# Routing of two expert layers: tokens turned and multiplied with the router inside the last attention group, rows scaled on ScalarE

### What does this kernel compute?

```python
h = x + attention(rmsnorm(x, norm1_w), wq, wk, wv, wo)      # 16 heads of 128, 4 key heads
xt = rmsnorm(h, norm2_w)                                    # h / sqrt(mean(h*h) + EPS) * norm2_w
logits = xt @ gate_w                                        # 8 experts
topv, topi = top_k(logits, 2)
probs = softmax(topv)
out = sum over the two chosen e of probs * ((silu(xt @ w1[e]) * (xt @ w3[e])) @ w2[e])
```

### Which lines change?

- The last group's order gets three new steps for each tile t: `hT` (TensorE turns the raw `h`), `hT_out` (ScalarE copies it to SBUF), `gate` (TensorE multiplies it with the router). The router's rows are multiplied once with norm2_w, so these logits lack only the row's 1/rms. The later turning, the copies on VectorE and `gate_logits` are gone.
- 1/rms is taken inside the choice, and scales the gap of the two best logits; ScalarE instead of VectorE scales the rows to be stored.
- The second half of the last tile's output products has its own PSUM bank and no longer waits for the additions of the first half.
- The weights of slot 0, which are expert 0's, are split without waiting for the owners; token and row numbers are worked out ahead of the owners, and the softmax weights after them.
- TensorE runs 14, 18 and 20 products of 512 columns (`spin`), which nothing reads, in three places of the routing.

```diff
+SPINS = (14, 18, 20)
@@ group_order
-            add("PE", ("out", i, k), 0.72, i + 1.3 + 0.2 * k, ("attn_low", i, 0), ("added", i, k - 1), ("out", i - 1, 1),
+            add("PE", ("out", i, k), 0.72, i + 1.3 + 0.2 * k, ("attn_low", i, 0), ("added", i, k - 1) if more or i < NT - 1 else ("added", i - 1, 1), ("out", i - 1, 1),
+        if not more and i == NT - 1:
+            for t in range(NT):
+                at = NT - 1 + (t + 1) / NT
+                add("PE", ("hT", t, 0), 0.22, at, ("added", t, 1), ("exp", NT - 1, REP - 1), ("hT", t - 1, 0), ("hT_out", t - 3, 0))
+                add("ACT", ("hT_out", t, 0), 0.33, at, ("hT", t, 0), ("hT_out", t - 1, 0))
+                add("PE", ("gate", t, 0), 0.25, at, ("hT_out", t, 0), ("gate", t - 1, 0))
+        def out_bank(i, k, order):
+            return 6 + (i + k) % 2 if i == NT - 1 and order is ORDERS[False] else 6 + i % 2
@@ ScalarE, group
+                    if what == "hT_out":
+                        act.wait_ge(S["hT_done"], NT * f + i + 1)
+                        act.activation(hT[:, i].rearrange("p c n -> p (c n)"), ps[:, i % 3, 0:D], ACT.Copy
+                                       ).then_inc(S["hT_out"], 1)
@@ ScalarE, moe
-                    act.wait_ge(S["y_ready"], u0 + (n + 1) * NT // 2)
+                act.wait_ge(S["rstd_ready"], f + 1)
+                for t in range(NT):
+                    act.activation(rows_out[:, t, :], h[:, t, :], ACT.Copy, scale=rstd[:, 0, t:t + 1]).then_inc(S["rows_ready"], 1)
...
+                    act.wait_ge(S["rows_ready"], NT * f + (n + 1) * NT // 2)
                     act.dma_start(rows_tiles[:, half, :], rows_out[:, half, :]).then_inc(S["rows_stored"], 16)
+                act.wait_ge(expert_in[0], 48 * (f + 1))
+                for k in range(2):
+                    split_up(f, 0, k, 0)
                 act.wait_ge(S["gap_ready"], f + 1)
                 act.activation(key[:], key[:], ACT.Exp).then_inc(S["gap_exp"], 1)
+                take_xs(f, 0)
                 act.wait_ge(S["owner_ready"], f + 1)
-                for tau in range(2):
-                    e = expert(f, tau)
-                    for k in range(2):
-                        split_up(f, tau, k, e)
-                take_xs(f, 0)
+                e = expert(f, 1)
+                for k in range(2):
+                    split_up(f, 1, k, e)
@@ VectorE, attention (f == 0)
+                    for c in range(DC):
+                        dve.tensor_scalar(gate[:, c, :], gate[:, c, :], cols[:, c, N2:N2 + 1], None, ALU.mult
+                                          ).then_inc(S["gate_ready"], 1)
@@ VectorE, route
                     if k == 1:
+                        n_std[0] += 1
+                        dve.wait_ge(S["std_ready"], n_std[0])
+                        dve.reciprocal(rstd[:, 0:1, :], std[:, 0:1, :]).then_inc(S["rstd_ready"], 1)
...
-                dve.tensor_tensor(key[:], top[:, 1, :], top[:, 0, :], ALU.subtract).then_inc(S["gap_ready"], 1)
-                dve.wait_ge(S["gap_exp"], f + 1)
-                ...
+                link(dve.tensor_tensor(key[:], top[:, 1, :], top[:, 0, :], ALU.subtract))
+                dve.wait_ge(S["rstd_ready"], f + 1)
+                dve.tensor_tensor(key[:], key[:], rstd[:, 0, :], ALU.mult).then_inc(S["gap_ready"], 1)
...
-                (owner: tiles, cube, ownerf, owner_ready)
                 dve.wait_ge(S["sources_ps"], f + 1)
...
                                          op0=ALU.add, op1=ALU.add).then_inc(S["row_ready"], 1)
+                for k in range(2):
+                    split_up(f, 0, k, 0)
+                (owner: tiles, cube, ownerf, owner_ready)
+                dve.wait_ge(S["gap_exp"], f + 1)
+                (wts: three operations)
@@ VectorE, moe
-                rstds()
-                for t in range(NT):
-                    dve.tensor_scalar(rows_out[:, t, :], h[:, t, :], rstd[:, 0, t:t + 1], None, ALU.mult
-                                      ).then_inc(S["y_ready"], 1)
-                take_turned(N2)
                 route(f)
+                take_xs(f, 0)
                 (split_up of slot 1 alone)
@@ TensorE
+            def spin(n):
+                for _ in range(n):
+                    pe.matmul(ps[:, 4, :], ones16[:], ones16x4, start=True, stop=True)
@@ TensorE, group
+                    if what == "hT":
+                        if i == 0:
+                            pe.wait_ge(S["exp_done"], softmax_n(gg, NT - 1, REP))
+                        pe.wait_ge(S["out_added"], REP * (NT * gg + i + 1))
+                        if i >= 3:
+                            pe.wait_ge(S["hT_out"], NT * f + i - 2)
+                        for c in range(DC):
+                            last = pe.transpose(ps[:, i % 3, c * P:(c + 1) * P],
+                                                h[:, i, c * P:(c + 1) * P], ident)
+                        last.then_inc(S["hT_done"], 1)
+                    if what == "gate":
+                        pe.wait_ge(S["hT_out"], NT * f + i + 1)
+                        for c in range(DC):
+                            last = pe.matmul(ps[:, 3, i * E:(i + 1) * E], hT[:, i, c, :], gate[:, c, :], start=(c == 0), stop=(c == DC - 1))
+                        if i == NT - 1:
+                            last.then_inc(S["logits_ps"], 1)
                     if what == "out":
+                        tail = i == NT - 1 and order is ORDERS[False]
...
+                        elif tail:
+                            pe.wait_ge(S["out_added"], REP * (NT * gg + i))
@@ TensorE, moe
-                for t in range(NT):
-                    turn_token(t, rows_out)
-                    if t:
-                        gate_logits(t - 1)
-                gate_logits(NT - 1)
-                n_turn[0] += 1
+                spin(SPINS[0])
                 pe.wait_ge(S["pick_ready"], f + 1)
...
                 last.then_inc(S["routing_ps"], 1)
+                spin(SPINS[1])
...
                 last.then_inc(S["sources_ps"], 1)
+                spin(SPINS[2])
                 pe.wait_ge(S["owner_ready"], f + 1)
```

More of the change, by code:

```diff
@@ L329, in macaron @@
         ones16 = sb("ones16", [P, P], BF16)
+        ones16x4 = ones16[:].rearrange("p (o n) -> p o n", o=1).broadcast_to([P, 4, P])
         causal = sb("causal", [P, T], BF16)
@@ L357, in macaron @@
             w_in = sb("w_in", [P, DC, REP * HD + HD], c=phase)
+            with ExitStack() as routing_phase:
+                hT = sb("hT", [P, NT, DC, P], c=routing_phase)
             w_qkv = sb("w_qkv", [P, 2, DC, REP * HD + HD], F32R, c=phase)
@@ L441, in macaron @@
             "logits_ps routing_ps pick_ready gap_ready gap_exp marked sources_ps token_ready row_ready "
-            "rstd_ready rows_stored base_ready x_sum "
+            "rows_ready rows_stored base_ready x_sum hT_done hT_out rstd_ready gate_ready "
             "xs_turned xsT_high xsT_ready up_done silu_done hid_ready hid_turned hidT_ready down_done ys_ready "
@@ L479, in macaron @@
         SECOND = group_order(True, opening=True)[0]
-        TURN_OF = [0, 4]
+        TURN_OF = [0, 3]
         class Group:
@@ L598, in _ @@
             moe(0)
-            sp.wait_ge(S["turned"], 3 * NT)
+            sp.wait_ge(S["turned"], 2 * NT)
             sp.dma_start(leftv, a["c_left"]).then_inc(S["left_in"], 16)
@@ L872, in moe @@
                 sqrt()
-                u0 = NT * (TURN_OF[f] + 1)
+                act.wait_ge(S["rstd_ready"], f + 1)
+                for t in range(NT):
+                    act.activation(rows_out[:, t, :], h[:, t, :], ACT.Copy, scale=rstd[:, 0, t:t + 1]).then_inc(S["rows_ready"], 1)
                 for n in range(2):
                     half = slice(n * NT // 2, (n + 1) * NT // 2)
-                    act.wait_ge(S["y_ready"], u0 + (n + 1) * NT // 2)
+                    act.wait_ge(S["rows_ready"], NT * f + (n + 1) * NT // 2)
                     act.dma_start(rows_tiles[:, half, :], rows_out[:, half, :]).then_inc(S["rows_stored"], 16)
+                act.wait_ge(expert_in[0], 48 * (f + 1))
+                for k in range(2):
+                    split_up(f, 0, k, 0)
                 act.wait_ge(S["gap_ready"], f + 1)
                 act.activation(key[:], key[:], ACT.Exp).then_inc(S["gap_exp"], 1)
+                take_xs(f, 0)
                 act.wait_ge(S["owner_ready"], f + 1)
-                for tau in range(2):
-                    e = expert(f, tau)
-                    for k in range(2):
-                        split_up(f, tau, k, e)
-                take_xs(f, 0)
+                e = expert(f, 1)
+                for k in range(2):
+                    split_up(f, 1, k, e)
                 for tau in range(NS):
@@ L938, in rwkv @@
                     place = slice(1 + t * P, 1 + (t + 1) * P)
-                    act.wait_ge(S["xT_ready"], 3 * NT + t + 1)
+                    act.wait_ge(S["xT_ready"], 2 * NT + t + 1)
```

(32 more changed lines are left out.)

### Where does the old version spend its time?

The page is one execution under the profiler, slowest core; times in us unless marked ns, Lnnn a source line. Parts: engine busy times, 40 slices in busy tenths (PEclk is TensorE's granted clock), DMA queues, the critical chain, the costliest instruction groups (busy, mean ns, idle before and its releaser), DMA issues.

```text
span 1300.5 us, 18374 instructions
## 1 busy us (share of the span) xinstructions
PE 1137.3 (87%) x6320; PEld 965.3 (74%) x6320; DVE 962.7 (74%) x2057; ACT 770.1 (59%) x1510; POOL 600.9 (46%) x450
## 2 busy tenths in 40 slices
PE   5899999999997599963398789999999999749994
PEld 4688888888886488851277578888888888638883
DVE  6677887887887677648756768788787788667773
ACT  6666676666664177732453666666666666237772
POOL 4666666657600144522512366665775560014451
PEclk9899999999999599986788899999999999859997
DMA  4100100100108311134100200010000011911113
GB/s 132 38 1 2 37 1 1 38 1 2 49 1 306 110 42 53 49 101 130 53 1 1 69 1 1 1 37 1 12 27 1 1 49 46 326 49 49 50 53 117
DMA packets 48651, 66.27 MB, mean 51 GB/s; under 512 B 5808, under 2 KB 34352, under 8 KB 48432
## 3 DMA queue, kind: packets, MB, share of 16 engines
q1 hardware_dynamic: 42032, 50.94, 11.9%
q0 software_dynamic: 4416, 12.06, 3.1%
q10 hardware_dynamic: 2112, 2.10, 0.5%
HBM read 54.86 MB, written 10.22 MB: 50 GB/s over the span
## 4 chain that ended last, share of the span: by engine, by line
PE 77%; DVE 11%; ACT 5%; POOL 2%; issue 2%; DMA 2%; SPq 0%; ACTq 0%; DVEq 0%; POOLq 0%
PE ps L1423 20%; PE ps L1425 19%; PE ps L1424 19%; PE ps L1493 9%; PE ps L1553 6%; PE ps L1541 2%; POOL probs L723 1%; DVE h L1127 1%; PE ps L1561 1%; PE ps L1395 1%; PE ps L1524 1%; DVE mixT L1357 1%; ACT probs L791 1%; DVE ps L1105 1%; DMA mixT<-y_dram 1%
## 5 line engine op out<-in xcount | busy, mean ns | idle before, releaser
L791 ACT ACTIVATE probs<-ps,negmax 128x128 f32<-128x128 f32 (+7 forms) x256 | 189.6, 741 | 90.2 <-DVE negmax L1105 86.9
L797 ACT ACTIVATE probsT<-ps 128x512 fp32r<-128x512 f32 x288 | 170.2, 597 | 116.7 <-PE ps L1493 115.4
L1111 DVE TENSOR_TENSOR probsT<-ps,probsT 128x512 fp32r<-128x512 f32 x288 | 196.1, 685 | 48.8 <-ACT probsT L797 47.2
L1105 DVE CUSTOM_DVE_ANT_0 ps<-ps,causal 128x128 f32<-128x128 f32 (+7 forms) x256 | 193.2, 761 | 26.0 <-PE ps L1425 24.0
L647 POOL TENSOR_TENSOR crossed<-crossed,rope 128x512 f32<-128x512 f32 x70 | 91.1, 1301 | 195.6 <-ACT crossed L777 195.6
L1493 PE MATMUL ps<-square,probs 128*128 128x128 f32 x1152 | 171.2, 274 | 0.1
L694 POOL DMA_INDIRECT xs<-rows_dram,token_of x46 | 69.7, 1516 | 204.5 <-DVE token_of L1202 177.5
L1493 PEld LDWEIGHTS ps<-square,probs 128*128 128x128 f32 x1152 | 141.0, 140 | 30.4 <-DVE probsT L1111 3.0
L1210 DVE TENSOR_TENSOR parts<-experts,parts 128x1024 fp32r<-128x1024 f32 x92 | 112.3, 1226 | 49.7 <-ACT parts L837 49.2
L1127 DVE SCALAR_TENSOR_TENSOR h<-ps,rowinv,h 128x256 f32<-128x256 f32 x256 | 123.6, 483 | 33.4 <-PE ps L1425 26.3
L1423 PE MATMUL ps<-keysT,queriesT 128*128 128x512 f32 (+4 forms) x384 | 141.9, 370 | 3.2 <-DVE straight L1081 1.4
(11 more groups left out here) (238 smaller groups left out, 2832.1 us busy)
## 6 DMA issues: line engine op xcount, KB each, us to landing
experts<-in_L_ffn_w_dram SPq DMA_DIRECT2D x48, 512.0 KB, 7.6
w_in<-in_L_ffn_wq_dram SPq DMA_DIRECT2D x8, 512.0 KB, 3.9
wo_in<-in_L_ffn_wo_dram SPq DMA_DIRECT2D x8, 512.0 KB, 5.9
rows_dram<-probs ACTq DMA_DIRECT2D x4, 512.0 KB, 8.7
probs<-y_dram SPq DMA_DIRECT2D x8, 256.0 KB, 4.2
mixT<-y_dram SPq DMA_DIRECT2D x8, 256.0 KB, 4.8
probs<-in_L_attn_x_dram SPq DMA_DIRECT2D x2, 512.0 KB, 4.6
w_in<-in_L_ffn_wk_dram SPq DMA_DIRECT2D x8, 128.0 KB, 4.8
```

Of the source, the lines that this page charges most:

```text
L791: act.activation(probs[:, i % 2, k, 0:w], ps[:, 2 * slot_n:2 * slot_n + 2, :].rearrange("p b n -> p (b n)")[:, at:at + w], ACT.Exp, bias=n ...
L797: act.activation(probsT[:, m % 3, 0, :], ps[:, 4 + m % 2, :], ACT.Copy).then_inc(S["probsT_high"], 1)
L1105: dve.tensor_tensor_reduce(out=row, in0=row, in1=causal[:, T - w:T], scale=-1.0, scalar=LARGEST, op0=ALU.add, op1=ALU.min, accum_out=negma ...
L1111: dve.tensor_tensor(probsT[:, m % 3, 1, :], ps[:, 4 + m % 2, :], probsT[:, m % 3, 0, :].bitcast(F32), ALU.subtract).then_inc(S["probsT_low ...
```

### How fast was the old version?

| what | value |
| --- | --- |
| median time of 3 runs | 1303.83 us (1302.98 to 1304.02) |
| the profiled execution's own time, and its span | 1302.31 us, 1300.5 us |
| TensorE (PE) busy | 1137.3 us, 87% |
| VectorE (DVE) busy | 962.7 us, 74% |
| ScalarE (ACT) busy | 770.1 us, 59% |
| chain that ended last, by engine | PE 77%, DVE 11%, ACT 5%, POOL 2% |
| 417.2 to 430.0 us: PE busy, granted clock, GB/s | 10.18 us, 0.50, 381 |
| 430.0 to 439.0 us: PE busy, DVE busy, granted clock | 0.68 us, 7.63 us, 0.50 |
| 441.4 to 449.5 us: PE busy, DVE busy, granted clock | 0.92 us, 6.63 us, 0.50 |

### What did the forecast say?

Around each of two routings one chain is all that runs. Per routing 12 - 3 + 3.5 - 2 = 10.5 us gained, twice 21, shaded to 20, gives 1284 us, 8 in 10 between 1276 and 1293.

### Did it help?

New time over old: 0.9862, so faster.

The changed kernel took 1285.48 us (median of 4, 1284.35 to 1286.81) against 1303.92 us for the kernel before: a ratio of 0.9862, 95% interval 0.9849 to 0.9876, or 18.4 us less.

A forecast was written before the change was run, and what follows sets the result against it.

The forecast's parts named there:

- The way to the logits: From complete h to the copy of the logits: 13.3 us shrink to about 2.2, removing 11 us per routing.
- The last output products without their wait: End of the last group: output products no longer wait for two additions of 0.49 us, 1 us gained per routing.
- The work moved into the last group: Seven tiles' transposes and gate products: 4 us of TensorE, gaps hide about one, 3 us charged per routing.
- Behind the choice: After the choice: up-products begin 1.5 us sooner and twelve take about 2 us less, 3.5 us gained; 2 us lost.
- the first up-product 1.5 us sooner: With tile 0 split during the gather and token numbers before the owners, up-products begin 1.5 us sooner.
- the twelve products 2 us faster: Up-products ran at 0.43 us each, granted clock 0.50; at full clock twelve take about 2 us less.
- the reciprocal and overrunning spins: Behind the choice: the reciprocal and the spin products that overrun cost 0.5 us per routing.
- the row store: Store of the rows, begun later and still taking 8.7 us, holds the gather up by 1.5 us per routing.
- The strongest way to the other side: Clock stays at half, 52 spins hold TensorE about 9.5 us per routing: 1306 us; chance of slower 0.04.
- The sum for a routing: All terms of one routing together: 12 - 3 + 3.5 - 2 = 10.5 us gained.
- shaded off 1 us: Whole kernel: the gain of twice 10.5, 21 us, was lowered to 20 us.

### Why was the prediction right, and the step that was too cheap?

The prediction was 1284 us, 8 in 10 between 1276 and 1293; the changed kernel took 1285.5 us, against 1303.9 before. A routing here is the stretch from the first tile that the last attention group completes to the first hidden tile of the experts; there are two. The main cause: the router's logits no longer wait, behind the last addition into `h`, for 1/rms, for eight scaled rows and for turned rows that VectorE copies tile by tile while TensorE works at half clock (granted 0.50). With only that way put back, and all else of the change kept, the kernel took 1298.4 us and the stretch from `h` to the logits was 13.3 us again. So 12.9 of the 18.4 us are this part's net gain (after what it costs in the group and in the opening), and the other parts brought 4.9 us over the kernel before.

- **The way to the logits.** The prediction said that the 13.3 us shrink to about 2.2. They shrank to 2.0 in the first layer (by 11.4 us), and from 13.2 to 1.6 in the second. Right.
- **The last output products without their wait.** It said 1 us. From the last tile's attention low part to the complete `h` it was 5.0 us before and is 4.0 now. Right.
- **The work moved into the last group.** This is the step that missed: the prediction saw 4 us of turning and router products for seven tiles, let the group's gaps hide one, and charged 3. The group became longer by 3.0 and 3.7 us although the last products had saved 1 us, so the move cost 4.0 and 4.7 us and next to nothing was hidden: TensorE was busy for 74.8 of 75.0 us there. The prediction also never asked whether the place was worth having. With the same steps put behind the group the kernel took 1278.9 us, 6.6 us less than with the steps inside: the group got 3.9 and 4.6 us shorter, and the logits came 4.6 and 4.5 us behind `h` instead of 2.0 and 1.6. About 4 of the 6.6 us lie in the routings; the rest lies where nothing was edited, in stretches that vary by 2 us from profile to profile. In a group where TensorE is the chain, its work was not hidden; behind the group the turning began 1.7 us before the last addition had ended, ran at full clock (0.27 us for a tile's transposes and 0.35 to 0.47 for its router products), and so cost 2.6 and 2.9 us behind `h`, less than inside.
- **Behind the choice.** It said 3.5 us gained (the first up-product 1.5 us sooner, the twelve products 2 us faster) and 2 lost (0.5 for the reciprocal and overrunning spins, 1.5 for the row store). From the logits to the first hidden tile 1.8 and 2.7 us were gained, and the terms had about their size. From the first up-product to the first hidden tile it was 2.1 and 2.4 us less: the clock. From the logits to the counts 0.4 us were lost in the first layer and 0.3 gained in the second: the spins. From the counts to the first up-product nearly nothing changed (15.2 and 14.9 us before, 15.0 and 14.9 after), since what the early split and the earlier token numbers gave, the row store took.
- **The row store.** The gather was issued 1.8 and 2.2 us after the token numbers, 0.9 and 0.8 before. In the kernel with the turning behind the group the stored rows landed 0.1 us after the numbers, the gather was issued 0.9 us after them, and the first up-product came 13.8 and 13.7 us behind the counts: 1.2 and 1.3 us sooner than in the changed kernel. That is the price of the hold and, in the first routing, of some 0.3 us of last spins, near the 1.5 of the prediction.
- **What the prediction did not say of these parts: they lean on one another.** Without the spins the kernel took 1290.5 us: the granted clock stayed at 0.50, the twelve up-products took 5.4 instead of 3.1 us, and from the logits to the first hidden tile it was 26.6 and 26.2 us, no less than the 26.0 and 26.1 of the kernel before (24.2 and 23.4 in the changed one). With the first slot's weights split behind the owners again it took 1290.8 us. There the first up-product started only 0.3 and 0.1 us later behind the counts, but TensorE had waited 2.5 us for it, the clock fell among the up-products (0.62 on average), and they took 4.6 us; from the logits to the first hidden tile it was 27.3 and 27.0 us. Another 1.3 and 2.0 us were lost earlier in its profiled execution, to first spins at half clock, which this edit does not touch. The two losses (5.0 and 5.3 us) and the 12.9 us of the main part sum to 23.2 us, more than the 18.4 in all, so the parts overlap and cannot simply be added.
- **The opening, not seen at all.** The router's rows are scaled once, in two operations of 128x8, which the prediction took as free. They took 2.38 and 1.31 us, beside GpSimd operations, and delayed the first rotations (VectorE's first step on the queries and keys) by 1.8 us. TensorE waited 2.4 us for these and came back at half clock. Moved to where GpSimd is idle, they took 0.23 us each. What that is worth in the whole time was not resolved: 1284.6 against 1285.5 us, and 1277.7 against 1278.9, with overlapping intervals.

The strongest way to the other side was a clock that stays at half under the spins, for 1306 us. It was real in part. In the first routing of the changed kernel the first fourteen spins began at half clock and rose after 2.7 us (0.71 on average), the last twenty fell to half and rose again (0.72); with the router's rows scaled earlier, nearly all fourteen ran at half, and VectorE waited 2.4 us for the counts. But the spins as a whole paid (1285.5 us with them, 1290.5 without), and no run came near losing the gain.

The sum for a routing, 10.5 us, was met (10.2 and 10.6 us) partly by luck, because the misses in it were of opposite sign: the work in the group cost 1.0 and 1.7 us more than was charged, the way to the logits gave 0.4 and 0.6 us more, and the part behind the choice 0.3 and 1.2 us more. Outside the routings the profiled executions lost 3.0 us, 1.9 up to the first completed tile and 1.1 between the routings, where the prediction had shaded off 1 us without a place for it. The 1.1 us are within what that unedited stretch varies by (593.5 to 595.6 us in eight profiles).

### What carries over to other kernels?

When normalising scales whole rows and only the order of their products counts at first, multiply the raw rows and scale the few results later: it takes the statistics off the path. Before such work is moved into a loop, ask which engine is the chain there; if it is the one that does the work, compare with the place right behind the loop. Fillers and a shorter wait behind them need each other: with either one alone the stretch from the logits to the first hidden tile was no shorter here than before the change. A tiny operation added to a busy opening should be placed by what the other engines run beside it, not by its own size.

### What did the runs show of the hardware?

VectorE's 128x8 `TENSOR_SCALAR` took 0.23 us alone and 2.38 us beside a 2.38 us GpSimd `TENSOR_TENSOR` that had begun 0.03 us earlier; it ended with it. The Trainium skill says in "SBUF — State Buffer", section "Who interferes with whom", that `tensor_scalar` is among the VectorE operations that can run in a mode with two ports, that in such a mode it contends with GpSimd for a shared pair of ports, and that whichever was issued first has the pair for its whole instruction while the other is blocked. The trace agrees: both scalings ended within 0.1 us of a GpSimd operation's end (the second at 22.90; L659's 2.49 us are two operations, of which the first ended near 22.9). With the spins left out, and again with the turning behind the group, only the first scaling met a GpSimd operation (2.36 us); the second took 0.22 us.

TensorE's granted clock had two levels, 0.50 (1.2 GHz; 0.43 us from one 512-column product to the next) and 1.00 (2.4 GHz; 0.23 us); a value between, such as 0.72, is the mean of a stretch that has both. It also fell while TensorE was busy: stretches of the kernel after, the 2.8 us of sixteen products of 23 columns, and the twenty spin products of 512 behind them.

```profile
432.70:435.50 2.80, 2.60 (x17) 1.57 (x18) 2.58 (x16) 0.00 (x0) 0.00 (x0) 1.00 1.09 382
435.50:441.50 6.00, 6.00 (x22) 2.23 (x20) 4.30 (x14) 0.00 (x0) 2.51 (x2) 0.72 0.37 125
```

These twenty spins began at full clock, fell to half and rose again, so they took 6.0 us; in the kernel with the turning behind the group the same twenty, behind the same sixteen, ran at full clock and took 4.5 us. Filler products thus have no fixed length, and what waits behind them in TensorE's order pays for it: the copy of the counts began 1.6 and 0.9 us behind the last step of the choice in the changed kernel's two layers, 2.9 and 2.7 us behind it in the kernel with the router's rows scaled earlier, and 1.0 us without fillers. Runs of the kernel with the rows scaled earlier lay 8 us apart (1280.6 to 1288.4 us), those of the changed kernel 2.5 and those of the kernel before within 3; that the fillers cause the wider spread was not shown.
